# MLP stage of a four-layer graph network: the row of destinations spread by a product with ones instead of a broadcasting load

**Profiler page.** The page is one execution under the profiler, slowest core; times in us unless marked ns, Lnnn a source line. Parts: engine busy times, 40 slices in busy tenths (PEclk is TensorE's granted clock), DMA queues, the critical chain, the costliest instruction groups (busy, mean ns, idle before and its releaser), DMA issues. The chain is left out here.

```text
span 3418.9 us, 48304 instructions
## 1 busy us (share of the span) xinstructions
PE 2189.3 (64%) x10165; PEld 1556.8 (46%) x10165; DVE 2142.0 (63%) x8782; ACT 1685.3 (49%) x4590; POOL 1540.6 (45%) x1489
## 2 busy tenths in 40 slices
PE   4673456377657877888528787787745445554666
PEld 2333414255446666666404343343345445454555
DVE  6796333188757787877747777777443334332999
ACT  2690102188735555555538888888533233332222
POOL 3202673400076676766365555555146555555000
PEclk9996667699956666656758989999967667767899
DMA  2596324399976676766448999999744444443898
GB/s 75 181 383 199 59 65 112 49 304 324 306 229 212 216 229 219 228 212 215 107 144 257 280 280 275 279 277 285 174 140 148 136 131 145 138 137 97 300 316 288
DMA packets 494677, 696.59 MB, mean 204 GB/s; under 512 B 66363, under 2 KB 357398, under 8 KB 485932
## 3 DMA queue, kind: packets, MB, share of 16 engines
q1 hardware_dynamic: 416414, 511.30, 47.0%
q0 software_dynamic: 63360, 130.75, 14.4%
q10 hardware_dynamic: 14736, 52.96, 4.3%
HBM read 394.91 MB, written 327.18 MB: 211 GB/s over the span
## 5 line engine op out<-in xcount | busy, mean ns | idle before, releaser
L274 POOL DMA_INDIRECT xs<-x_d,table_src x400 | 383.9, 960 | 532.7 <-DVE x L1502 159.5
L274 POOL DMA_INDIRECT xs<-n_d,srcI x200 | 210.0, 1050 | 428.7 <-DVEq L1151 270.3
L250 DVE RECIPROCAL rs<-root 128x4 f32<-128x4 f32 (+3 forms) x253 | 52.3, 207 | 520.0 <-ACT root L269 359.3
L1860 PE MATMUL bank<-xs,same 128*128 128x129 f32 x400 | 116.2, 382 | 320.9 <-ACT sums L1829 199.4
L1829 ACT ACTIVATE sums<-bank 128x129 f32<-128x129 f32 x200 | 55.5, 277 | 422.2 <-DMA v_d<-nv 278.0
L274 POOL DMA_INDIRECT xd<-x_d,table_dst x200 | 215.3, 1076 | 65.1 <-issue 65.1
L274 POOL DMA_INDIRECT xd<-n_d,dstI x200 | 212.8, 1064 | 63.8 <-issue 62.2
L1860 PEld LDWEIGHTS bank<-xs,same 128*128 128x128 f32 x400 | 81.9, 254 | 344.7 <-ACT sums L1829 214.8
L1721 POOL DMA_INDIRECT r_d<-rd,out_row x200 | 196.6, 983 | 90.2 <-issue 59.7
L1657 PEld LDWEIGHTS bank<-nmsg,same 128*128 128x128 f32 x400 | 63.6, 200 | 279.4 <-issue 163.5
L1657 PE MATMUL bank<-nmsg,same 128*128 128x128 f32 x400 | 103.1, 342 | 135.9 <-ACT sums L1589 67.0
(11 more groups left out here) (393 smaller groups left out, 7320.1 us busy)
## 6 DMA issues: line engine op xcount, KB each, us to landing
n_d<-T SPq DMA_DIRECT2D x98, 528.0 KB, 3.6
nt<-n_d SPq DMA_DIRECT2D x49, 1056.0 KB
r<-r_d SPq DMA_DIRECT2D x98, 520.0 KB
bc<-dst_d SPq DMA_DIRECT2D x170, 256.0 KB
r_d<-nv SPq DMA_DIRECT2D x49, 528.0 KB
v_d<-nv SPq DMA_DIRECT2D x49, 528.0 KB
nv<-v_d SPq DMA_DIRECT2D x49, 528.0 KB
x_d<-x SPq DMA_DIRECT2D x100, 256.0 KB
```

What stands on the lines that cost most here:

```text
L274: pool.indirect_dma_start(out=out, out_offset=None, in_=table, in_offset=bass.IndirectOffsetOnAxis(ap=index, axis=0)).then_inc(s, 16)
L1860: nc.tensor.matmul(sum_p[:, 0:D + 1], same[:, s % 4, j, :], xs[:, s, j, 0:D + 1], start=True, stop=False)
```

**Starting point.**

- Runs: 3371.44, 3419.38, 3425.39 us; median 3419.38 us
- Profiled execution: time 3420.7 us, span 3418.9 us, mean granted TensorE clock 0.785
- Busy over the span: PE 64%, PEld 46%, DVE 63%, ACT 49%, POOL 45%
- Memory traffic: 696.59 MB, mean 204 GB/s
- Loads of `bc`, all stages: 170, 256 KB each
- First and last load of `bc` in the MLP stage (L1424): 1709.5 and 2422.9 us

**Task.**

```python
h = jnp.maximum(_layernorm(x, axis=-1), 0.0)
...
src_f = node_features[src]
dst_f = node_features[dst]
edge_in = jnp.concatenate([src_f, dst_f, edge_features], axis=1)
h = jax.nn.relu(edge_in @ We1 + be1)
edge_msg = jax.nn.relu(h @ We2 + be2)
node_in = jnp.concatenate([dst_f, edge_msg], axis=1)
h2 = jax.nn.relu(node_in @ Wn1 + bn1)
node_msg = jax.nn.relu(h2 @ Wn2 + bn2)
agg = jax.ops.segment_sum(node_msg, dst, num_segments=node_features.shape[0])
return node_features + agg
```

**Patch.** The load of `bc` brings the 512 destinations into one partition only (`to_row`). A new part of TensorE, `spread`, multiplies a row of ones by it, which puts the row into all 128 partitions of a PSUM bank (`bc_p`, the eighth bank, unused by the stage before). VectorE compares from there. The part stands last in TensorE's list with a lag of 4 groups; it waits for the load and until VectorE has made `same` of the group before from the same bank. The semaphore `same_ready` starts one higher, and the total's wait for it is raised to match.

```diff
--- before.py
+++ after.py
@@ -1351,7 +1351,7 @@
             xs, hs, sums = (sb(n, [P, 4, G, D], F32, c) for n in ("xs", "hs", "sums"))
             xd, hd = (sb(n, [P, S8, G, D], F32, c) for n in ("xd", "hd"))
             efT = sb("efT", [64, 4, G * P], F32, c)
-            bc = sb("bc", [P, 4, G * P], F32, c)
+            to_row = sb("to_row", [1, 4, G * P], F32, c)
             st = sb("st", [P, S8, norms, 6], F32, c)
             tmp = sb("tmp", [P, 2, 3, norms], F32, c)
             root, rs, nb = (sb(n, [P, S8, norms], F32, c) for n in ("root", "rs", "nb"))
@@ -1376,11 +1376,11 @@
                         "summed", "scaled", "h_ready", "hT_ps", "hsT_in", "hdT_in",
                         "hid_ps", "hid_in", "msg_ps", "msg_in", "nhid_ps", "nhid_in", "nmsg_ps", "nmsg_in", "same_ready",
                         "sum_ps", "sum_in", "set_up", "r_link", "x3_ready"))
-            tail_link, weighted = sem("mlp_tail_link"), sem("mlp_weighted")
+            tail_link, weighted, bc_ps = sem("mlp_tail_link"), sem("mlp_weighted"), sem("mlp_bc_ps")
             rows_in = [sem(f"mlp_rows_in{s}") for s in range(S8)]
             ef_in, bc_in, stored = ([sem(f"mlp_{n}{s}") for s in range(4)] for n in ("ef_in", "bc_in", "stored"))
             first_in = [sem(f"mlp_first_in{s}") for s in range(4)]
-            hs_p, hd_p, hid_p, msg_p, nhid_p, nmsg_p, sum_p = bank[0], bank[1], bank[2], bank[3], bank[4], bank[5], bank[6]
+            hs_p, hd_p, hid_p, msg_p, nhid_p, nmsg_p, sum_p, bc_p = bank
 
             def count4(g, s, dmas=1):
                 return (g - s % 4) * (4 * dmas) + 16 * dmas
@@ -1418,10 +1418,10 @@
                         sp.dma_start(efT[:, s % 4, :], t["edge_attr_T"][:, bass.ds(g * (G * P), G * P)]).then_inc(ef_in[s % 4], 16)
 
                     def bc_used(g, s):
-                        sp.wait_ge(same_ready, g + 1)
+                        sp.wait_ge(bc_ps, g + 1)
 
                     def load_bc(g, s):
-                        sp.dma_start(bc[:, s % 4, :], dst_d[bass.ds(g * (G * P), G * P)].partition_broadcast(P)).then_inc(
+                        sp.dma_start(to_row[:, s % 4, :], dst_d[bass.ds(g * (G * P), G * P)].rearrange("(a e) -> a e", a=1)).then_inc(
                             bc_in[s % 4], 16)
 
                     def first_used(g, s):
@@ -1471,6 +1471,7 @@
                     dve.wait_ge(sum_in, 1)
                     dve.sem_inc(set_up, 1)
                     dve.sem_inc(nv_ready, 4)
+                    dve.sem_inc(same_ready, 1)
                     for s in range(4):
                         dve.sem_inc(stored[s], 16)
                         dve.sem_inc(nx_stored[s], 32)
@@ -1489,8 +1490,8 @@
                         nc.vector.tensor_copy(hdT[:, s % 2, :], hd_p[:, :]).then_inc(hdT_in, 1)
 
                     def sames(g, s):
-                        dve.wait_ge(bc_in[s % 4], count4(g, s))
-                        equal_rows(same[:, s % 2, :, :], bc[:, s % 4, :], g).then_inc(same_ready, 1)
+                        dve.wait_ge(bc_ps, g + 1)
+                        equal_rows(same[:, s % 2, :, :], bc_p[:, :], g).then_inc(same_ready, 1)
 
                     def own(g, s):
                         dve.wait_ge(stored[s % 4], count4(g, s))
@@ -1629,6 +1630,11 @@
                         nc.tensor.matmul(hid_p[0:32, :], W["We1c"][0:64, 0:32], efT[:, s % 4, :], start=False,
                                          stop=True).then_inc(hid_ps, 1)
 
+                    def spread(g, s):
+                        hold("pe", pe, bc_in[s % 4], count4(g, s))
+                        pe.wait_ge(same_ready, g + 1)
+                        nc.tensor.matmul(bc_p[:, :], ones[0:1, :], to_row[:, s % 4, :], start=True, stop=True).then_inc(bc_ps, 1)
+
                     def message(g, s):
                         pe.wait_ge(hid_in, g + 1)
                         nc.tensor.matmul(msg_p[:, :], W["We2"][0:32, :], hid[:, s % 2, :], start=True, stop=True).then_inc(msg_ps, 1)
@@ -1649,7 +1655,7 @@
                     def total(j):
                         def part(g, s):
                             if j == 0:
-                                pe.wait_ge(same_ready, g + 1)
+                                pe.wait_ge(same_ready, g + 2)
                                 pe.wait_ge(first_in[s % 4], count4(g, s))
                                 pe.wait_ge(nmsg_in, g + 1)
                             before = sums[:, s % 4, j - 1, :] if j else sums[:, (s - 1) % 4, G - 1, :]
@@ -1658,7 +1664,7 @@
                             nc.tensor.matmul(sum_p[:, 0:D], carry[:, s % 4, j, :], before, start=False, stop=True).then_inc(sum_ps, 1)
                         return part
                     pipeline(pe, NGE, [(total(0), 6), (nhidden, 5), (total(1), 6), (hidden, 4), (total(2), 6),
-                                       (nmessage, 5), (message, 4), (total(3), 6), (transposes, 3)], S8)
+                                       (nmessage, 5), (message, 4), (total(3), 6), (transposes, 3), (spread, 4)], S8)
 
 
         with phase() as c:
```

**Effect.** Change in run time: +2.3%.

The kernel after takes 3466.96 us (median of 10 runs, 3442.95 to 3486.12) against 3408.97 us (median of 10, 3365.76 to 3425.39). The medians lie 58 us apart. The ratio is 1.0228, with a 95% interval of 1.0174 to 1.0282; it leaves out executions over 1.5% above the fastest of their kernel, four of the ten of the kernel before. So the change is slower clear of noise, and whether by more than 2% is not settled. The profiled execution took 3491.37 us, with a span of 3489.6 us; like that of the kernel before, it is slower than the median.

What follows compares the result with a forecast made beforehand. A loop among ScalarE, VectorE and TensorE, fullest on ScalarE, was taken to set the MLP stage's pace, not loads. 3419 + 10 (product) - 15 (smaller load) gave about 3414 us, range 3355 to 3455 us.

Steps and rivals of the forecast that it cites:

- The step that failed: MLP stage, VectorE's compare: making `same` from PSUM costs at most 0.1 us of VectorE's slack.
- The load: MLP stage: 256 KB less per group, 6.5% of traffic; no engine seen stopped for loads, so 0 to 15 us gained.
- The product: TensorE, after the transposes: one 1.02 us product per group fits the 2.39 us idle before its first total.
- The wait for the 0/1 matrix `same`: TensorE, before the product: product ends near 2117.7 against the total's 2117.64; product delay counted 0.2 us per group, 10 us.
- The strongest way to the other side: Product falls whole onto TensorE-ScalarE loop, its wait on `same` pushes next totals: 1.5 us x 50 = 75 us, 3494 us.

**Why the prediction was wrong.**

The forecast was 3414 us, within 2% of the kernel before, and 3355 to 3455 us. Measured were 3467 us, against 3409 us for the kernel before; the ratio is 1.0228 (1.0174 to 1.0282).

**The main cause.** VectorE's compare, which makes the 0/1 matrix, now reads its 512 destinations from a PSUM bank and no longer from SBUF. With everything of the change in place but the load, which stayed broadcasting, the kernel was at 1.0236 (1.0205 to 1.0267). With only the compare's operand put back to SBUF it was at 1.0052 (1.002 to 1.0084): 1.8 of 2.36 points. With the compare from PSUM as the only change, without the product and the new waits, it was at 1.0134 (1.0088 to 1.0179), of which up to 0.7 points may be due to the zeros that it compared with. On one chip this compare alone (3492.92 us, MLP stage 701.2 us) cost more than everything else of the change together with the compare in SBUF (3473.74 us, MLP stage 681.8 us).

**The step that failed** was that the compare's read of PSUM costs "at most 0.1 us of VectorE's slack", a bound with no row behind it. Of VectorE's own time that was true: 0.68 us from either memory, and VectorE had idle time to spare. But the cost fell elsewhere. With the compare from PSUM, TensorE's signals reach their waiters later. The semaphore of a group's last transposition rose 0.07 us after the recorded end on the mean in the kernel before, 2.11 us in the kernel after, 2.13 us with the broadcasting load kept, 1.45 us with the compare from PSUM alone, and 0.36 us with the product and all waits but the compare in SBUF. With the product moved ahead of the second total it was 0.43 us, but the product's own semaphore was 2.01 us late. In a slow period of the kernel after, ScalarE's copy of the first total starts 4.99 us after that total's recorded end, and TensorE then idles 3.46 us before the second total. That this is how the late signals become time is read from such periods, not tested by itself. ScalarE's wait for the hidden product also grew, to 60.3 us of 540 from 7.2, but this isn't shown to be the compare's: in 500 us it was 32.9 us with the compare from PSUM and 31.1 us with it from SBUF, each with the broadcasting load.

**The load.** That no transfer limits the stage was right. With the load alone changed the transfers' busy share fell from 0.91 to 0.84 and nothing was gained: 1.007 (1.0027 to 1.0112). The whole change cost the same with either load (1.0228 and 1.0236). The gain was put at 0 to 15 us, and the sum took the whole 15; they weren't there.

**The product.** That it fits into TensorE's idle time was right: alone, read by nobody, it gave 1.0006 (0.9957 to 1.0055). A cost of some us isn't ruled out; in one trace of each, the MLP stage took 655.7 us with it and 643.8 us without.

**The wait for the 0/1 matrix `same`.** TensorE's new wait for it was put at 0.2 us per group, 10 us. With TensorE's wait added to the lone product the kernel was at 1.0124 (1.0053 to 1.0195), 42 us. In one trace of each the MLP stage was only 16 us longer than in the kernel before, and 4 us longer than with the product alone. With all waits of the change but the compare in SBUF it was at 1.0052 (1.002 to 1.0084), or 18 us of 3450. So the size of this term isn't settled; 10 us is at the low end.

**The strongest way to the other side** was given as 3494 us, through the product and its wait pushing TensorE's totals. The totals were pushed, but mostly not by these alone: with both in place and the compare in SBUF, 0.5% remains. Together with the compare from PSUM the product's place does count: ahead of the second total, where its wait for the 0/1 matrix is met long before, the change was at 1.0112 (1.0034 to 1.019) in place of 1.0228. How the two add up isn't separated.

**Left open.** Why a read of PSUM by VectorE, of a bank that nobody else touches at that time, makes TensorE's signals late isn't shown. Reading PSUM isn't enough by itself: in the kernel before, too, VectorE copies a bank of 128x512 from PSUM once per group (0.63 us), and the signal of the last transposition came 0.07 us late on the mean. Whether the moment of the read counts was not tested. In the slow period of the kernel after, the compare had ended at 2114.29 us, and the late signals came after it, up to 2123 us. The compare isn't the only thing that goes with late signals either: with it in SBUF, the signals of the nodes' hidden product were 2.75 us late on the mean, by the 8 that the trace holds. Nor is it shown whether the product's results or only the semaphores come late. The Trainium skill, "PSUM — Partial Sum Buffer", section "Specifications (TRN2)", has ScalarE and VectorE read PSUM in parallel at full bandwidth as long as no bank collides. The trace agrees for VectorE itself: its compare took 0.68 us from either memory. No run here tells where the delay of the others arises.

**What to carry to other kernels.**

Moving an operand from SBUF to PSUM can cost the engines that wait for TensorE's results and not the one that reads the operand (here 1.8 points, with the reader's 0.68 us unchanged): price it by those waits, not by the reader's duration. When a waiter sits idle long after the recorded end of the product that it waits for, believe the waiter, and check against the code whether it waits for the load that the profile names at all. To tell a new product's cost from that of its reader, run the product with nobody reading it. Look at the stage's own length beside the whole time: here one rise of 42 us showed only 16 us in the stage that was changed.

**What the runs showed of the hardware.**

- TensorE's signals can come 3 to 6 us after the recorded end of a product. In one slow period of the kernel after, the semaphores of the new product, of the first total and of the last of the products of 512 columns behind it rose at 2072.95, 2073.02 and 2073.08 us, though by the records those products ended at 2066.99, 2067.85 and 2069.71 us.
- The granted clock fell behind such a wait. In another slow period TensorE idled 3.35 us before 2106.92; the row of 2108.2 to 2111.5 us then has the clock at 0.50 (1.2 GHz), and that of 2112 to 2116 us has it at 1.00 (2.4 GHz) again:

```profile
2108.20:2111.50 3.30, 3.30 (x5) 0.36 (x3) 3.30 (x11) 1.31 (x4) 0.00 (x0) 0.50 0.74 256
2112.00:2116.00 4.00, 4.00 (x27) 3.06 (x26) 2.43 (x12) 3.88 (x10) 2.84 (x3) 1.00 1.03 324
```

  The Trainium skill, "TensorE: Matmul & The Clock Gate", section "HAM oscillation — how this bites in real kernels", tells of waits between bursts of products that send the clock down again and again. The trace agrees: from 1850 to 2350 us the clock was at 1.2 GHz for 105.3 us in the kernel after, and for 68.3 us in the kernel before.
- Two more products of 512 columns per group in TensorE's idle stretch cost nothing that could be measured (1.0202 against 1.0228), and the granted clock was 0.92 with them and 0.89 without. The two ratios come from separate series of runs.
